# Attention outputs to feature rows: SBUF-to-SBUF transfers in place of transposes

### What is the reference?

```python
def attn(x):                       # x is already normalised
    q = (x @ Wq + bq).reshape(B, T, 16, 32)
    kv = ((x @ Wdown + bdown) @ Wup + bup).reshape(B, T, 16, 64)
    k, v = jnp.split(kv, 2, axis=-1)
    q, k = apply_rope(q), apply_rope(k)
    att = softmax(einsum('bthd,btgd->bthg', q, k) / sqrt(32))
    return einsum('bthg,btgd->bthd', att, v).reshape(B, T, 512) @ Wout + bout
x = x + attn(layernorm(x))
x = x + ffn(layernorm(x))          # 512 -> 64, 16 hidden values per channel, -> 512
```

### Which lines change?

ScalarE copies the head outputs from PSUM to SBUF, one instruction per tile, in a layout with the quadrants of heads apart. Sixteen transfers of 32 partitions each then swap quadrants of heads with quadrants of partitions, so that rows become features. ScalarE copies the high part from there, and GpSimd, in place of VectorE, subtracts it for the low part. The VectorE turn, the TensorE transposes and their PSUM bank are gone from this stage. The staging tile of one weight and some bias rows move to other buffers (not shown).

```diff
 sync step:
+                if live(s - 2):
+                    wait_block(sp, o_evacuated, TILES, s - 2)
+                    wait_block(sp, oT_split, 1, s - 3)
+                    for head in range(QUAD):
+                        for quad in range(QUAD):
+                            sp.dma_start(o_heads[DH * head:DH * head + DH, quad].rearrange("p c t d -> p (c t d)"),
+                                         o_quad[DH * quad:DH * quad + DH, head].rearrange("p c t d -> p (c t d)")
+                                         ).then_inc(o_in, 16)
...
 gpsimd:
+            def outputs_lo(b):
+                wait_block(pool, o_in, 16 * QUAD * QUAD, b)
+                wait_block(pool, oT_hi, 1, b)
+                nc.gpsimd.tensor_tensor(by_quadrant(oT[LO]), o_heads[:, :, :, :, :].rearrange("p q c t d -> p q (c t) d"),
+                                        by_quadrant(oT[HI]).bitcast(F32), ALU.subtract).then_inc(oT_split, 1)
 gpsimd step:
                     normalise(s - 1)
+                if live(s - 2):
+                    outputs_lo(s - 2)
                 if live(s):
                     add_bias(s, k_turned, k_col, bk_col, k_ready)
...
 scalar:
+            def outputs_evacuated(b):
+                wait_block(act, o_in, 16 * QUAD * QUAD, b - 1)
+                for t in range(TILES):
+                    wait_half(act, o_done, b, t)
+                    nc.scalar.copy(o_quad[:, :, :, t, :].rearrange("p q c j -> p c q j"),
+                                   ps[:, BANK_O + t, :].rearrange("p (j c q) -> p c q j", c=KC, q=QUAD)
+                                   ).then_inc(o_evacuated, 1)
+            def outputs_hi(b):
+                wait_block(act, o_in, 16 * QUAD * QUAD, b)
+                wait_block(act, y_done, TILES, b - 1)
+                nc.scalar.copy(by_quadrant(oT[HI]),
+                               o_heads[:, :, :, :, :].rearrange("p q c t d -> p q (c t) d")).then_inc(oT_hi, 1)
 scalar step:
                 if live(s - 3):
                     ln2_apply(s - 3, 1 - par)
+                if live(s - 2):
+                    outputs_evacuated(s - 2)
                 if live(s - 1):
                     exps(s - 1, 0)
...
                 if live(s - 2):
-                    copy_hi(s - 2, oT_done, oT[HI], oT_hi, BANK_OT)
+                    outputs_hi(s - 2)
                 if live(s - 3):
                     ffn_input_biased(s - 3)
                     relus(s - 3)
...
 vector step:
-                if live(s - 2):
-                    turn_outputs(s - 2)
...
-                if live(s - 2):
-                    split_lo(s - 2, oT_hi, oT[HI], oT[LO], oT_split, BANK_OT)
...
 tensor step:
-                if live(s - 2):
-                    oT_transposes(s - 2, (x2T_split, 2, s - 3))
```

More of the change, by code:

```diff
@@ L131, in preln_block @@
         p_diag = sb("p_diag", [P, C, 2, TILES, QUAD, PAIRS, H])
-        o_tok = sb("o_tok", [P, TILES, H, DH])
-        oT = [sb(f"oT_{n}", [P, KC, TOK], F32R) for n in ("hi", "lo")]
+        o_quad = sb("o_quad", [P, QUAD, KC, TILES, DH])
+        o_heads = sb("o_heads", [P, QUAD, KC, TILES, DH])
+        oT = [sb(f"oT_{n}", [P, KC, TILES, QUAD, DH], F32R) for n in ("hi", "lo")]
         x1 = sb("x1", [P, TILES, D])
@@ L141, in preln_block @@
         s_ffn = sb("s_ffn", [P, TOK])
-        stage = sb("stage", [P, KC, D])
         h_ffn = sb("h_ffn", [P, HALF_I, TOK])
@@ L148, in preln_block @@
         wq_raw = h_ffn[:, :, :].rearrange("p i t -> p (i t)").rearrange("p (c n) -> p c n", c=KC)
-        wo_raw = stage[:, :, :]
+        wo_raw = [half[:, :, :, :, :].rearrange("p q c t d -> p (q c t d)").rearrange("p (c n) -> p c n", c=2)
+                  for half in (o_quad, o_heads)]
         wu_raw = x1b[0][:, :, :].rearrange("p t d -> p (t d)").rearrange("p (h two d) -> p h two d", two=2, d=DH)
@@ L153, in preln_block @@
         w2_raw = out_tok[0][:, 0, :]
-        bias_rows = [o_tok[:, 0], o_tok[:, 1], out_tok[1][:, 0, :].rearrange("p (h d) -> p h d", d=DH)]
+        bias_rows = [prob[:, t].rearrange("p n g -> p (n g)").rearrange("p (h d) -> p h d", d=DH)
+                     for t in range(TILES)] + [out_tok[1][:, 0, :].rearrange("p (h d) -> p h d", d=DH)]
         bias_turn = [x1[:, 0, :], x1[:, 1, :], out_tok[1][:, 1, :]]
@@ L215, in preln_block @@
         o_done = sem("o_done")
-        o_turned = sem("o_turned")
-        oT_done = sem("oT_done")
+        o_evacuated = sem("o_evacuated")
+        o_in = sem("o_in")
         oT_hi = sem("oT_hi")
@@ L245, in preln_block, with by_quadrant @@
         PASSES = ((HI, HI), (HI, LO), (LO, HI))
+        def by_quadrant(turned):
+            return turned[:, :, :, :, :].rearrange("p c t q j -> p q (c t) j")
         def live(b):
@@ L335, in _ @@
                 sp.dma_start(row, src.to_broadcast([P, H, DH])).then_inc(biases_in, 16)
-            weight_in(3, wo_raw, Wout.rearrange("(c p) n -> p c n", p=P))
+            for half in range(2):
+                weight_in(3, wo_raw[half], Wout.rearrange("(c p) n -> p c n", p=P)[:, 2 * half:2 * half + 2])
             weight_in(4, wi_raw, Win.rearrange("(c p) n -> p c n", p=P))
@@ L362, in weight_parts @@
                     (wv[part][:, :, :], wu_raw[:, :, 1, :]), (wq[part][:, :, :], wq_raw[:, :, :]),
-                    (wo[part][:, :, :], wo_raw[:, :, :]),
+                    (wo[part][:, 0:2, :], wo_raw[0]), (wo[part][:, 2:4, :], wo_raw[1]),
                     (wi[part][:, :, :, :], wi_raw[:, :, :].unsqueeze(2).to_broadcast([P, KC, 2, M])),
                     (w2o[part][:, :], w2_raw[:, :])]
-        WEIGHT_OF = (0, 1, 1, 2, 3, 4, 5)
-        W_D, W_K, W_V, W_Q, W_O, W_I, W_2 = 1, 2, 3, 4, 5, 6, 7
+        WEIGHT_OF = (0, 1, 1, 2, 3, 3, 4, 5)
+        W_D, W_K, W_V, W_Q, W_O, W_I, W_2 = 1, 2, 3, 4, 6, 7, 8
         @block.gpsimd
@@ L484, in tail @@
             def tail(e, f):
+                outputs_lo(f)
                 ln2(f)
@@ L506, in wait_half @@
                 eng.wait_ge(signal, b * 2 + (i + 1))
+            def outputs_evacuated(b):
+                if isinstance(b, int) and b == 0:
+                    act.wait_ge(weights_lo, W_O)
+                wait_block(act, o_in, 16 * QUAD * QUAD, b - 1)
[9 more added lines that the diff above has]
+                               o_heads[:, :, :, :, :].rearrange("p q c t d -> p q (c t) d")).then_inc(oT_hi, 1)
             def ln_apply(b, src, rstd_sb, shift, shift_ready, dst, ready):
@@ L535, in weights_high @@
                 for n, (hi, raw) in list(enumerate(weight_parts(HI)))[first:last]:
-                    act.wait_ge(weights_in[WEIGHT_OF[n]], 32 if WEIGHT_OF[n] == 5 else 16)
+                    act.wait_ge(weights_in[WEIGHT_OF[n]], 32 if WEIGHT_OF[n] in (3, 5) else 16)
                     nc.scalar.copy(hi, raw).then_inc(weights_hi, 1)
@@ L638, in tail @@
             def tail(e, f):
+                outputs_evacuated(f)
                 ln2_apply(e, e % 2)
-                copy_hi(f, oT_done, oT[HI], oT_hi, BANK_OT)
+                outputs_hi(f)
                 copy_hi(e, x2T_done, x2T[HI], x2T_hi, BANK_OT)
@@ L729, in center_scores @@
                                             ALU.subtract).then_inc(s_centered, 1)
[L731 to L736, removed]
             def latent_lo(b):
@@ L841, in tail @@
             def tail(e, f):
-                turn_outputs(f)
-                split_lo(f, oT_hi, oT[HI], oT[LO], oT_split, BANK_OT)
                 split_lo(e, x2T_hi, x2T[HI], x2T[LO], x2T_split, BANK_OT)
@@ L951, in hidden_sums @@
                             last.then_inc(g_done, 1)
[L953 to L956, removed]
             lat_v_rows = [part[:, :, :, :, :].rearrange("p t c q r -> p (t c q r)") for part in lat_v]
@@ L974, in out_product @@
                 weights(b, W_O)
-                wait_block(pe, oT_split, 2, b)
+                wait_block(pe, oT_split, 1, b)
                 if live(b + 2):
@@ L979, in out_product @@
                     wait_bank(pe, *bank_users)
-                tok = slice(P * t, P * t + P)
                 for n, (a, w) in enumerate(PASSES):
                     for c in range(KC):
-                        last = nc.tensor.matmul(ps[:, BANK_S + t, :], oT[a][:, c, tok], wo[w][:, c, :],
+                        last = nc.tensor.matmul(ps[:, BANK_S + t, :], oT[a][:, c, t].rearrange("p q j -> p (q j)"), wo[w][:, c, :],
                                                 start=(n + c == 0), stop=(n == 2 and c == KC - 1))
@@ L989, in head_outputs @@
                 wait_block(pe, vrows_turned, TILES, b)
-                wait_bank(pe, (v_turned, TILES, b + 1), (o_turned, TILES, b - 1))
+                wait_bank(pe, (v_turned, TILES, b + 1), (o_evacuated, TILES, b - 1))
                 wait_block(pe, pdiag_in, 16 * R, b)
@@ L1026, in step @@
                 if live(s - 3):
-                    x2T_transposes(s - 3, 1 - par, (out_summed, TILES, s - 4), (oT_split, 2, s - 3))
+                    x2T_transposes(s - 3, 1 - par, (out_summed, TILES, s - 4))
```

(9 more changed lines are left out.)

### What does the profiler show before the change?

One profiled execution on the slowest core, in us unless ns is written; L12 is line 12 of the kernel. 1 busy time (PEld: TensorE's weight loads), 2 busy tenths in 40 slices (PEclk: granted clock), 3 DMA queues, 4 the chain that ended last, 5 costly groups with the idle time before them and its releaser, 6 DMA issues.

```text
span 902.3 us, 22504 instructions
## 1 busy us (share of the span) xinstructions
PE 858.3 (95%) x8704; PEld 727.4 (81%) x8704; DVE 757.8 (84%) x1165; ACT 529.8 (59%) x1096; POOL 542.3 (60%) x527
## 2 busy tenths in 40 slices
PE   4879999999999999999999999999999999999865
PEld 3668888888888888888888888888888888888654
DVE  4698888899888889988888998888899888888742
ACT  5635565656756565675656566565656656554443
POOL 4577765566566556666655666665566666566330
PEclk9999999999999999999999999999999999999986
DMA  8222332332333133233223323322332332222201
GB/s 250 97 84 81 105 97 50 101 100 85 96 104 94 46 105 105 78 96 105 81 58 105 102 81 96 105 86 54 105 100 82 97 105 81 59 83 77 66 24 46
DMA packets 36110, 80.55 MB, mean 89 GB/s; under 512 B 13424, under 2 KB 13936, under 8 KB 36080
## 3 DMA queue, kind: packets, MB, share of 16 engines
q1 hardware_dynamic: 36080, 80.13, 29.9%
HBM read 38.16 MB, written 16.78 MB: 61 GB/s over the span
## 4 chain that ended last, share of the span: by engine, by line
PE 91%; DVE 4%; ACT 2%; POOL 1%; DMA 0%; issue 0%; ACTq 0%; POOLq 0%
PE ps L983 21%; PE ps L923 19%; PE ps L967 10%; PE ps L874 9%; PE ps L948 7%; PE ps L996 6%; PE ps L893 6%; PE ps L906 5%; PE ps L934 5%; PE ps L1008 3%; ACT h_ffn L549 0%; DVE stats L678 0%; DMA x_tok<-in_L_attn_x_dram 0%; ACT out_tok L512 0%; ACT x_unread L527 0%
## 5 line engine op out<-in xcount | busy, mean ns | idle before, releaser
L397 POOL TENSOR_TENSOR k_col<-k_col,bk_col 128x1024 f32<-128x1024 f32 x32 | 77.2, 2413 | 118.9 <-DVE k_col L689 118.9
L549 ACT ACTIVATE h_ffn<-s_ffn,b_col,w_col 128x256 f32<-128x256 f32 x256 | 129.7, 590 | 2.9
L591 ACT ACTIVATE g_parts<-ps,b_col 64x128 fp32r<-64x128 f32 x64 | 23.2, 363 | 158.8 <-PE ps L948 158.0
L431 POOL TENSOR_TENSOR prob<-prob,p_rsum 128x512 f32<-128x512 f32 x64 | 66.7, 1063 | 64.7 <-DVE p_rsum L752 64.7
L512 ACT ACTIVATE out_tok<-x,shift,rstd 128x512 f32<-128x512 f32 x64 | 48.7, 808 | 67.4 <-POOL shift L391 67.4
L777 DVE TENSOR_TENSOR x<-ps,x_res 128x512 f32<-128x512 f32 x64 | 44.3, 691 | 41.1 <-PE ps L983 40.1
L397 POOL TENSOR_TENSOR v_col<-v_col,bv_col 128x1024 f32<-128x1024 f32 x32 | 77.4, 2419 | 0.0
L397 POOL TENSOR_TENSOR q_col<-q_col,bq_col 128x1024 f32<-128x1024 f32 x32 | 76.0, 2374 | 2.1 <-DVE q_col L689 2.1
L449 POOL TENSOR_TENSOR x1b<-x,bo_row 128x1024 f32<-128x1024 f32 x32 | 76.8, 2400 | 0.0
L441 POOL TENSOR_TENSOR x_res<-x_res,bo_row 128x1024 f32<-128x1024 f32 x32 | 76.7, 2398 | 0.0
L983 PE MATMUL ps<-wo_hi,oT_hi 128*128 128x512 f32 x256 | 74.2, 412 | 1.6 <-DVE oT_lo L672 1.6
(11 more groups left out here) (116 smaller groups left out, 2280.5 us busy)
## 6 DMA issues: line engine op xcount, KB each, us to landing
x_tok<-in_L_attn_x_dram SPq DMA_DIRECT2D x32, 512.0 KB, 4.0
k_diag<-k_col SPq DMA_DIRECT2D x128, 128.0 KB, 2.4
x_res<-in_L_attn_x_dram SPq DMA_DIRECT2D x32, 512.0 KB, 4.7
out_dram<-out_tok SPq DMA_DIRECT2D x32, 512.0 KB, 3.0
p_diag<-pT SPq DMA_DIRECT2D x256, 32.0 KB, 2.0
h_ffn<-in_L_attn_Wq_dram SPq DMA_DIRECT2D x1, 1024.0 KB, 8.1
stage<-in_L_attn_Wout_dram SPq DMA_DIRECT2D x1, 1024.0 KB, 7.1
x1b<-in_L_attn_Wup_dram SPq DMA_DIRECT2D x1, 512.0 KB, 5.9
```

The source lines that it names most:

```text
L397: nc.gpsimd.tensor_tensor(v, v, bias_col[:, :].unsqueeze(1).to_broadcast([P, TILES * 32, H]), ALU.add).then_inc(ready, 1)
L431: nc.gpsimd.tensor_tensor(prob[:, t], prob[:, t], p_rsum[:, t, :].unsqueeze(2).to_broadcast([P, QUAD * R, H]), ALU.mult).then_inc(p_ready, 1)
L549: last = nc.scalar.activation(h_ffn[:, n, :], s_ffn[:, :], ACT.Relu, bias=b1_col[:, n:n + 1], scale=w1_col[:, n:n + 1])
```

### How long did it take before?

| | |
|---|---|
| median of 3 runs | 905.67 us (903.8 to 907.37) |
| the profiled execution, its own time | 904.36 us |
| its span | 902.3 us |
| busy: TensorE matmul, VectorE, ScalarE, GpSimd | 95%, 84%, 59%, 60% |
| chain of waits that ended last | TensorE 91%, VectorE 4%, ScalarE 2%, GpSimd 1% |
| a step, between two issues of the output store at 473.24 and 499.64 | 26.4 us |
| granted TensorE clock, mean | 0.986 |

### What was predicted before the run?

A loop from head outputs through transfers to output product and next head outputs was taken to bound the kernel: 19.1 + 11.5 = 30.6 us against 26.4, about 4.2 us lost in some 31 steps, 130 us; 1035 us, range 985 to 1075.

### Faster or slower?

The kernel now needs 26.7% more time.

| | before | after |
|---|---|---|
| median | 905.69 us (903.8 to 907.37, 4 runs) | 1147.36 us (1145.69 to 1147.83, 4 runs) |
| ratio after to before | | 1.267, 95% interval 1.265 to 1.269 |
| the profiled execution, its time and span | 904.36, 902.3 us | 1147.11, 1145.3 us |
| busy: TensorE, VectorE, ScalarE, GpSimd | 95%, 84%, 59%, 60% | 80%, 61%, 49%, 54% |
| granted TensorE clock, mean | 0.986 | 0.893 |

The kernel is 241.7 us slower, and 31 times the 7.76 us that a step grew is 240.6. So nearly all of the loss lies in the steps, and one step explains it. First the page after: the busy share of TensorE and its granted clock, both in tenths by slices of the span, and the chain that ended last, by engine and by line (L315 is the line of the sixteen issues, L1011 the output product, L996 the key and value products).

A forecast was written before the change was run, and what follows sets the result against it.

The forecast's parts named there:

- a loop through the transfers: Head outputs, way to feature rows, output product, next block's head outputs: 30.6 us against a step of 26.4.
- The way into the transfers: Head outputs end at 470.97, ScalarE is busy to 473.74, two evacuations end near 474.9, then SyncE issues sixteen transfers.
- the sum: Loop time: 19.1 us from head outputs to operands, plus 11.5 us from output product to next head outputs, 30.6 us.
- The pieces up to the operands: Sixteen issues 9.9 us, landing 2.0, ScalarE copy 1.1, GpSimd subtraction 2.4; operands ready at about 490.
- the output product follows the operands at once: TensorE starts the output product when operands are ready, about 490; 11.55 us from there to the next head outputs' end.
- 2 x 4.2 were counted: Loss per step from the loop, about 4.2 us in each of some 31 steps, 130 us.
- The gain: Taking eight transposes out of TensorE's queue: about 0.9 us in each of 32 blocks, some 29 us.
- The other side named: Sixteen transfers issued and landed at twice the pace: chain fits the step, 877 us; faster by over 0.5% had chance 0.04.

### Why was the prediction wrong, and what it had right?

The main cause of the 242 us is the number of transfers. Sixteen are issued one after another by SyncE in 10.04 us a step, in a loop that every block must close: output product, VectorE's sum and the work behind it, store, two loads and the sixteen issues in SyncE's list, landing, ScalarE's copy, output product. With the same bytes in four transfers, without the exchange between partitions, the kernel took 918.2 us; with the exchange and a quarter of the bytes in sixteen it took 1148.3 us, as against 1147.4 with the change. Behind the wait two things add to it: twelve other products run late, and they run at half the clock.

- **That a loop through the transfers, and not TensorE's work, sets the step: right.** The chain of waits went from 91% TensorE to 40%, with 27% in SyncE's queue.
- **The way into the transfers: right in size, by luck, and not in kind.** The prediction let the issues start when ScalarE has evacuated the head outputs, 3.9 us after these end. They started 4.5 us after (522.84 against 518.36), in the next step 4.0, and the evacuation had ended 0.8 and 0.2 us before that. What ended last was SyncE's own list: the store of the final output, which waits for VectorE, and two loads. The trace before had shown the second of these loads issued until 475.13, later than the 474.9 at which the prediction let the sixteen start. Both ways hang on the output product, so the sum came out nearly the same.
- **The pieces up to the operands: right in size.** From the end of the head outputs to the operands of the output product the sum had 19.1 us. It took 19.3 (from 518.36 to 537.64). Issuing was put at 9.9 us and took 10.04; landing at 2.0 and took 1.9; copy and subtraction at 3.5 and took 1.04 and 2.38.
- **That the output product follows the operands at once: this step failed.** The prediction noted that the feed-forward part stood behind the same ScalarE wait and said that it seemed to end just in time. It looked only at the ReLUs. Ahead of them in ScalarE's list is the copy of the feed-forward input out of PSUM, and the key products need the bank that it frees; they stand before the output product in TensorE's list. So twelve key and value products, due before the gap, ran after it, and the output product began 22.7 us after the head outputs, not 19.1. From its operands to the end of the next head outputs the sum had 11.5 us, and it took 15.0 (537.64 to 552.62). With that copy put ahead of the wait and the gap filled with useless products, a step took 30.87 us, where 30.6 was predicted.
- **That products cost after the gap what they cost before: this was not considered, and it is the largest part of the miss.** After 5.9 us of idle TensorE ran at 0.50 of its clock for the next 5.5 us, and the twelve products took about 5.5 us, not the 2.8 of before. With useless products in the gap alone the kernel took 1077.0 us, 70 less. The Trainium skill, "TensorE: Matmul & The Clock Gate", Part 1, tells of these two levels and that being idle brings the lower one. The trace agrees: 1.00 before the gap and 0.50 behind it.
- **The size.** Per step, 3.5 us were missed (34.13 against 30.6): 2.6 for the clock (34.13 to 31.50 with the gap filled), 0.6 for the order of the products (31.50 to 30.87 with both), 0.3 left over (30.87 against 30.6). The split hangs on what is mended first: the order alone gave 1.2 us (34.13 to 32.97), and the clock then 2.1. The time with both, 1058.9 us, is still 24 us above the 1035 predicted. The 0.3 us make 8 of them. Most of the rest lies in the last two steps, where the list is short: from one output product to the next, 20.0 and 17.5 us before (828.50, 848.51, 866.00), but 29.5 and 28.8 us with the loop (961.97, 991.42, 1020.25). That is 20.8 us lost, where 2 x 4.2 were counted.
- **The gain: right in size, and out of reach.** 0.9 us a step, some 29 us in all, was forecast for the transposes. It only appears when nothing waits: with four transfers and the loads issued behind them the step took 25.5 us against 26.4, and the kernel 886.7 us, 19 us less than before. The last two output products still waited for their operands there, 3.4 and 5.0 us, and the clock fell. These two kernels leave out the exchange between partitions, so they are no way to do the change; they say what it would be worth if the exchange were cheap to issue. Moving the sixteen ahead of the loads, or issuing some of them from another engine, was not tried.
- **The other side named: partly shown.** It said that with issuing and landing at twice the pace the chain would fit in the step and the time be 877 us. With a quarter of the issues it did not fit at first (918.2 us): with the megabyte of loads ahead in the queue the four landed after 4.7 us. With the loads behind they landed after 2.1 us, and it did (886.7 us).

### What carries over to other kernels?

Price a group of small transfers by how many there are: here 0.63 us each, one after another, whether of 8, 32 or 128 KB, and set against that the work that they replace, here 0.9 us. When a wait is put into an engine's list, go through everything behind it in that list up to what frees a buffer or a bank, and ask who needs it first; a useful order can be to put those short operations ahead of the wait. And count a long idle gap of TensorE twice, as the gap and as the slow products after it: gaps of 5.2 and 5.9 us brought the lower clock here, one of 1.0 us did not. Whether the clock matters is shown by useless products in the gap. Last, look at what stands ahead of new transfers in their queue: here a store and two loads, and not the data, set when they began.

### What did the runs show of the hardware that was not expected?

- More work made the kernel faster: 638 useless products took 70 us off, since the granted clock stayed at 1.00 in place of 0.50 behind the gap. Moving the gap only moved the slow products, from the key and value products to the output product (1120.8 us). A wait of 1.0 us left the clock at 1.00.
- The time to issue a transfer did not depend on its size: sixteen of 8 KB took 10.03 us and of 32 KB 10.04, four of 128 KB took 2.44 and 2.50 in the steps shown. The Trainium skill, "DMA: Bandwidth & Descriptors", section "Issuing engines are not separate DMA queues", calls the sequencer's time to initiate a DMA "usually small relative to the DMA itself". The measurement differs here: one issue takes 0.63 us, a third of the 1.9 us to landing, and sixteen in a row last 10 us.
- The same four transfers landed 4.7 us after their issue with two loads of 512 KB ahead of them in the queue, and 2.1 us with the loads behind. With sixteen slow issues this does not reach the end of the group: around 500 us the slowest of them took 5.2 us to land, but the last is issued 9.5 us after the first and lands in 1.9 us. What in the queue or the engines makes them wait was not told apart.
- The Trainium skill, the same page, section "Rules for kernel authors", says that a transfer whose pattern on the SBUF side steps over whole partitions in a later dimension addresses the wrong bytes, and that such blocking is to be done with separate DMAs or on the DRAM side. No run here shows it; if it holds, the exchange between partitions can't simply be folded into four such transfers.
